# Graph layer with a soft-selected feed-forward: exponents in other batches, another order of loads, plain products and first sets, residual sums in GpSimd's last chunk

### What is the reference?

```python
# x 1354x256, adj 1354x1354 (0 or 1), positions 128x256, value_weight 128x256x256
def gnn(x, adj, W_self, b_self, W_nb, b_nb, W_comb, b_comb):
    mask = (adj > 0).astype(x.dtype)
    deg = jnp.sum(mask, axis=1, keepdims=True)
    agg = mask @ x / jnp.maximum(deg, 1.0)
    combined = jnp.concatenate([x @ W_self + b_self, agg @ W_nb + b_nb], axis=-1)
    return jax.nn.relu(combined @ W_comb + b_comb)

def ffn(x, positions, scales, value_weight, out_W, out_b):
    distances = jnp.linalg.norm(x[:, :, None, :] - positions[None, None, :, :], axis=-1)
    attn = jax.nn.softmax(scales / (distances + 0.1), axis=-1)
    return jnp.einsum('btn,btd,nde->bte', attn, x, value_weight) @ out_W.T + out_b

x = x + gnn(layernorm(x), adj, ...)
x = x + ffn(layernorm(x)[None], ...)[0]
```

### What was edited?

The loads of the features move to the head of SyncE's queue, and the four weight loads to ScalarE's. The batches of exponents become tiles 0 to 4, 5 to 7, 8 to 9 and 10 (from 0 to 2, 3 to 6, 7 to 8, 9 and 10), at other places of the lists. The first chunk's plain products of tiles 0 and 1 stand together at step 8, in two PSUM banks, and that of tile 2 behind the tile loop. The ramp takes both chunks of sets 0 and 1 before sets 2 and 3, and the split of the second chunk's values moves into the tile loop. The eleven residual sums of GpSimd all move to its last chunk.

```diff
@@ -52,7 +52,7 @@
-RAMP = ((0, 0), (1, 0), (2, 0), (1, 1), (0, 1), (3, 0), (2, 1), (3, 1))
+RAMP = ((0, 0), (1, 0), (0, 1), (1, 1), (2, 0), (3, 0), (2, 1), (3, 1))
@@ -252,6 +252,7 @@
         plain_bank = bank[7]
+        first_plain_bank = [bank[7], bank[6], bank[7]]
@@ -305,14 +306,10 @@
             for dst, src, signal in (
-                    (w_self, W_self.rearrange("(p k) o -> p k o", k=K), w_self_in),
-                    (w_nb, W_nb.rearrange("(p k) o -> p k o", k=K), w_nb_in),
-                    (w_comb[:, 0], W_comb[0:D, :].rearrange("(p k) o -> p k o", k=K), w_comb_in[0]),
-                    (w_comb[:, 1], W_comb[D:2 * D, :].rearrange("(p k) o -> p k o", k=K), w_comb_in[1]),
+                    (x_sb[:, groups[0]], x_v[:, groups[0]], x_in[0]),
+                    (x_sb[:, groups[1]], x_v[:, groups[1]], x_in[1]),
                     (b_cols[:, 0], b_self.rearrange("(p k) -> p k", k=K), b_cols_in),
                     (b_cols[:, 1], b_nb.rearrange("(p k) -> p k", k=K), b_cols_in),
-                    (x_sb[:, groups[0]], x_v[:, groups[0]], x_in[0]),
-                    (x_sb[:, groups[1]], x_v[:, groups[1]], x_in[1]),
                     (pos[:], positions, pos_in),
@@ -442,30 +439,30 @@
                     low_turned(s - 1)
-                if s in (6, 8, 10):
+                if s in (6, 8):
                     low_tokens((s - 6) // 2)
...
                     mix_tokens((s - 5) // 2)
-                if s == LAST:
+                if s == 8:
                     pool.wait_ge(v_in[1], 16)
                     mix_experts(1)
+                if s == LAST:
+                    pool.wait_ge(v_hi_raw, 2)
+                    low_raw(1)
+                    pool.wait_ge(v_hi_mix, 2)
+                    low_mix(1)
                 pool.wait_ge(scale2, s + 1)
...
+            low_tokens(SETS - 2)
             low_turned(LAST)
             mix_tokens(SETS - 1)
-            pool.wait_ge(v_hi_raw, 2)
-            low_raw(1)
             low_tokens(SETS - 1)
-            pool.wait_ge(v_hi_mix, 2)
-            low_mix(1)
...
             mix_experts(2)
-            for t in range(4):
-                residual(t)
             pool.wait_ge(v_hi_raw, 3)
@@ -473,8 +470,6 @@
                 add_plain(t).then_inc(plain_added, 1)
-            for t in range(4, LAST - 1):
-                residual(t)
             base = steps[0]
@@ -516,10 +511,12 @@
                 add_plain(t).then_inc(plain_added, 1)
-            residual(LAST - 1)
-            residual(LAST)
+            for t in range(2):
+                residual(t)
             pool.wait_ge(plain_scaled, FINAL * PLAIN)
             add_plain(2).then_inc(plain_added, 1)
+            for t in range(2, TILES):
+                residual(t)
@@ -567,6 +564,11 @@
+            act.dma_start(w_self, W_self.rearrange("(p k) o -> p k o", k=K)).then_inc(w_self_in, 16)
+            act.dma_start(w_nb, W_nb.rearrange("(p k) o -> p k o", k=K)).then_inc(w_nb_in, 16)
+            for w in range(2):
+                act.dma_start(w_comb[:, w], W_comb[w * D:(w + 1) * D, :].rearrange("(p k) o -> p k o", k=K))\
+                   .then_inc(w_comb_in[w], 16)
             act.wait_ge(consts_made, 3)
@@ -651,7 +653,7 @@
                 nc.scalar.activation(neg_max[0:r, a:b], peak[0:r, a:b], ACT.Copy, scale=-1.0).then_inc(negated, 1)
-                act.wait_ge(negated, (3, 7, 9, 10, 11).index(b) + 1)
+                act.wait_ge(negated, (5, 8, 10, 11).index(b) + 1)
                 for t in range(a, b):
@@ -667,8 +669,8 @@
-            def scale_plain(to, t, cols):
-                src = plain_bank.rearrange("p (j n c) -> p n j c", j=2, n=PAIR)
+            def scale_plain(to, t, cols, bank=plain_bank):
+                src = bank.rearrange("p (j n c) -> p n j c", j=2, n=PAIR)
                 for e in range(PAIR):
@@ -677,20 +679,33 @@
                 act.wait_ge(attn_made, t + 1)
-                scale_plain(plain_acc[:, t], t, lambda e: attn[:, t, e:e + 1])
+                scale_plain(plain_acc[:, t], t, lambda e: attn[:, t, e:e + 1], first_plain_bank[t])
             for s in range(TILES):
+                r = rows(s)
+
+                def deviation():
+                    act.wait_ge(moments2, s + 1)
+                    nc.scalar.activation(std[0:r, s:s + 1], mv[0:r, s, 1:2], ACT.Sqrt, bias=eps[0:r]).then_inc(std2, 1)
+
+                if s == 8:
+                    deviation()
                 if s + 2 < TILES:
...
                     high_mixed_tokens((s - 6) // 2)
+                if s == LAST:
+                    act.wait_ge(v_in[1], 16)
+                    act.wait_ge(agg, TILES)
+                    high_raw(1)
+                    act.wait_ge(v_mixed, 2)
+                    high_mix(1)
+                if s != 8:
+                    deviation()
                 if s >= 2:
                     distances(s - 2)
-                r = rows(s)
-                act.wait_ge(moments2, s + 1)
-                nc.scalar.activation(std[0:r, s:s + 1], mv[0:r, s, 1:2], ACT.Sqrt, bias=eps[0:r]).then_inc(std2, 1)
                 act.wait_ge(scale2, s + 1)
@@ -698,35 +713,27 @@
                       .then_inc(weights_act, 1)
-                if s == 6:
-                    exponents(0, 3)
                 if s == 7:
-                    for t in range(3):
+                    exponents(0, 5)
+                if s == 9:
+                    for t in range(5):
                         weights(t)
-                if s == 9:
-                    exponents(3, 7)
+                    first_plain(0)
+                    first_plain(1)
                 if s == 10:
-                    for t in range(3, 7):
-                        weights(t)
-                if s >= 8:
-                    first_plain(s - 8)
-
-            act.wait_ge(v_in[1], 16)
-            act.wait_ge(agg, TILES)
-            high_raw(1)
-            act.wait_ge(v_mixed, 2)
-            high_mix(1)
+                    first_plain(2)
+
+            exponents(5, 8)
+            for t in range(5, 8):
+                weights(t)
             distances(9)
-            exponents(7, 9)
             turned_tokens(LAST)
-            weights(7)
-            weights(8)
             high_mixed_tokens(SETS - 1)
             distances(10)
-            exponents(9, 10)
+            exponents(8, 10)
             exponents(10, 11)
-            weights(9)
-            weights(10)
+            for t in range(8, TILES):
+                weights(t)
@@ -953,34 +960,33 @@
                     squares(s - 2)
+                if s >= 8:
+                    interactions(s - 3)
                 dve.wait_ge(std2, s + 1)
...
                                                ALU.mult, ALU.mult).then_inc(scale2, 1)
-                if s >= 3:
+                if 3 <= s < 8:
                     interactions(s - 3)
...
                     make_mask(s + 4)
-                if s == 7:
-                    for t in range(3):
+                if s == 8:
+                    for t in range(5):
                         invert_total(t)
-                if s == 10:
-                    for t in range(3, 7):
-                        invert_total(t)
             squares(9)
+            ramp_set(0)
             interactions(8)
-            ramp_set(0)
-            invert_total(7)
-            invert_total(8)
+            for t in range(5, 8):
+                invert_total(t)
+            ramp_set(1)
+            ramp_set(2)
+            squares(10)
             interactions(9)
-            ramp_set(1)
-            squares(10)
-            ramp_set(2)
+            ramp_set(3)
             interactions(10)
-            ramp_set(3)
-            invert_total(9)
-            invert_total(10)
+            for t in range(8, TILES):
+                invert_total(t)
             for n in range(4, 8):
@@ -1132,14 +1138,14 @@
-            def plain_products(t, b, ks=range(K)):
+            def plain_products(t, b, ks=range(K), dst=plain_bank):
                 for k in ks:
...
                     vl = v_lo[b][:, 2 * k:2 * k + 2].rearrange("p j n c -> p (j n c)")
-                    nc.tensor.matmul(plain_bank, hi, vh, start=(k == 0), stop=False)
-                    nc.tensor.matmul(plain_bank, hi, vl, start=False, stop=False)
-                    last = nc.tensor.matmul(plain_bank, lo, vh, start=False, stop=(k == K - 1))
+                    nc.tensor.matmul(dst, hi, vh, start=(k == 0), stop=False)
+                    nc.tensor.matmul(dst, hi, vl, start=False, stop=False)
+                    last = nc.tensor.matmul(dst, lo, vh, start=False, stop=(k == K - 1))
                 if k == K - 1:
@@ -1198,14 +1204,12 @@
                     last.then_inc(weights_turned, 1)
-                if s >= 8:
+                if s == 8:
                     pe.wait_ge(v_made, 1)
-                    pe.wait_ge(xT2_lo, s - 7)
-                    if s == 8:
-                        pe.wait_ge(weights_act, 7)
-                    else:
```

(14 more changed lines are left out.)

### What does the profiler show before the change?

How to read it: one execution, slowest core, us unless ns; L and a number is a source line. 1 busy time by engine, 2 the same in 40 slices (tenths; PEclk the granted TensorE clock), 3 DMA queues, 4 the chain that set the end, 5 groups by cost and what they waited for, 6 DMA issues and landing times.

```text
span 1036.7 us, 20514 instructions
## 1 busy us (share of the span) xinstructions
PE 1006.6 (97%) x7183; PEld 940.5 (91%) x7183; DVE 911.0 (88%) x1282; ACT 358.8 (35%) x746; POOL 772.9 (75%) x671
## 2 busy tenths in 40 slices
PE   8988789999999999999999999999999999999996
PEld 7887689999999999999999999999999999999995
DVE  6876779999999999999999999999999999999996
ACT  3577323333323333323333323333323333323321
POOL 4534598777788777788777788777778777778763
PEclk9998899999999999999999999999999999999999
DMA  7410011011111111111011111001111101111001
GB/s 244 161 64 1 21 41 40 22 39 40 40 40 40 26 35 40 40 40 40 26 35 40 40 40 40 32 28 40 40 40 40 37 23 40 40 40 40 20 1 54
DMA packets 23572, 45.65 MB, mean 44 GB/s; under 512 B 1830, under 2 KB 5306, under 8 KB 23556
## 3 DMA queue, kind: packets, MB, share of 16 engines
q1 hardware_dynamic: 23556, 45.44, 14.1%
HBM read 44.05 MB, written 1.39 MB: 44 GB/s over the span
## 4 chain that ended last, share of the span: by engine, by line
PE 89%; DVE 5%; ACT 2%; POOL 1%; issue 1%; DMA 0%; SPq 0%; ACTq 0%; DVEq 0%; POOLq 0%
PE ps L1158 20%; PE ps L1160 20%; PE ps L1159 20%; PE ps L1140 8%; PE ps L1141 8%; PE ps L1142 8%; DVE normed L900 1%; PE ps L1281 1%; DVE attn L933 1%; PE ps L1105 1%; PE ps L1107 0%; PE ps L1106 0%; DMA x_sb<-in_x_dram 0%; DVE normed L998 0%; DVE x_sb L947 0%
## 5 line engine op out<-in xcount | busy, mean ns | idle before, releaser
L900 DVE SCALAR_TENSOR_TENSOR skip<-ps,attn_cur,skip 128x640 f32<-128x640 f32 x496 | 404.1, 877 | 37.6 <-PE ps L1160 37.6
L900 DVE SCALAR_TENSOR_TENSOR normed<-ps,attn_cur,normed 128x640 f32<-128x640 f32 x496 | 399.3, 875 | 37.8 <-PE ps L1160 37.8
L673 ACT ACTIVATE adj_sb<-ps,attn_cur 128x256 f32<-128x256 f32 x374 | 157.4, 472 | 599.4 <-PE ps L1142 590.9
L398 POOL TENSOR_TENSOR early<-early,adj_sb 128x512 f32<-128x512 f32 x189 | 232.9, 1233 | 165.9 <-ACT adj_sb L673 165.9
L1158 PE MATMUL ps<-y_hi,t_hi 128*128 128x256 f32 x896 | 253.7, 283 | 4.8 <-POOL y_lo L394 4.3
L1158 PE MATMUL ps<-v_hi,t_hi 128*128 128x256 f32 x896 | 253.5, 283 | 1.1 <-DVE skip L900 0.9
L1160 PE MATMUL ps<-y_hi,t_lo 128*128 128x256 f32 x896 | 253.1, 283 | 0.0
L1159 PE MATMUL ps<-y_lo,t_hi 128*128 128x256 f32 x896 | 252.5, 282 | 0.0
L1159 PE MATMUL ps<-v_lo,t_hi 128*128 128x256 f32 x896 | 252.3, 282 | 0.0
L1160 PE MATMUL ps<-v_hi,t_lo 128*128 128x256 f32 x896 | 251.9, 281 | 0.0
L1158 PEld LDWEIGHTS ps<-y_hi,t_hi 128*128 128x128 f32 x896 | 169.9, 190 | 10.9 <-POOL y_lo L394 4.5
(11 more groups left out here) (149 smaller groups left out, 1364.6 us busy)
## 6 DMA issues: line engine op xcount, KB each, us to landing
v_raw<-_L_ffn_value_weight_dram SPq DMA_DIRECT2D x64, 512.0 KB, 3.7
adj_sb<-in_adj_dram SPq DMA_DIRECT2D x10, 677.0 KB, 4.1
x_sb<-in_x_dram SPq DMA_DIRECT2D x2, 512.0 KB, 5.2
out_dram<-b_rep SPq DMA_DIRECT2D x7, 128.0 KB, 1.7
early<-in_L_gnn_W_comb_dram SPq DMA_DIRECT2D x2, 256.0 KB, 3.7
adj_sb<-in_adj_dram SPq DMA_DIRECT2D x1, 391.4 KB
out_dram<-bias_bc SPq DMA_DIRECT2D x3, 128.0 KB, 1.7
early<-in_L_gnn_W_self_dram SPq DMA_DIRECT2D x1, 256.0 KB, 2.8
```

What stands on the lines that cost most here:

```text
L398: return nc.gpsimd.tensor_tensor(plain_acc[:, t], plain_acc[:, t], scaled[t], ALU.add)
L673: last = nc.scalar.activation(to[:, e].rearrange("p (j c) -> p j c", j=2), src[:, e], ACT.Copy, scale=cols(e))
L900: return nc.vector.scalar_tensor_tensor(a, five_at(q, h, e, r), scalar(r, t, e), a, ALU.mult, ALU.add)
```

### How fast was the old version?

| | |
|---|---|
| time, median of 3 | 1039.9 us (1038.94 to 1042.03) |
| profiled execution: time, span | 1038.45 us, 1036.7 us |
| TensorE busy | 1006.6 us (97%) |
| VectorE busy | 911.0 us (88%) |
| GpSimd busy | 772.9 us (75%) |
| ScalarE busy | 358.8 us (35%) |
| granted TensorE clock, mean | 0.989 |

### Did it help?

The kernel needs nearly the same time, 0.19% less.

| | before | after |
|---|---|---|
| time, median of 12 | 1040.44 us (1038.75 to 1042.39) | 1039.03 us (1037.18 to 1040.64) |
| ratio to before, 95% interval | | 0.9981 [0.9972, 0.9990] |
| profiled execution: time, span | 1038.45, 1036.7 us | 1040.46, 1038.7 us |

The change gave 0.2%. The two profiled executions lie at opposite ends of their kernels' spreads, so the traces alone say 2.0 us slower. They tell where the time went; the medians tell how much.

A forecast was written before the change was run, and what follows sets the result against it. Only the part before TensorE saturates, from about 140 us, was taken to allow gain, through its idle and low clock. Gains of 2, 2.6 and 4.3 us (8.9) less 1.4 left 7.5 us: 1032.4 us, within 1025.5 to 1038.0.

The forecast's parts named there:

- The front: Kernel start: the feature load, now first issue on its queue instead of behind six, was to gain 2 us.
- what comes back later: Last two tiles' exponents holding up the fifth set, and residual sums before GpSimd's final sums: 1.4 us lost, guessed.
- Table loads: ScalarE's chain: four exponent batches instead of five need five table loads instead of seven, gaining 2.6 us.
- the low part: Second chunk's values: low part made inside the tile loop, so the 4.3 us wait on it goes.
- slower case: Ramp stays limited by VectorE's adds, clock 0.76 holds 20 us more, costing 4.8 us: 1044.7 us; chance of slower 0.06.

### Why was the prediction wrong?

The kernel gained 1.4 us in the medians (0.9981 [0.9972, 0.9990]) where 7.5 us were forecast, and 1039.03 us lie above the range of 1025.5 to 1038.0. Two steps failed. The front, the load of the features, was counted as 2 us of gain, and VectorE's first moments started 2.1 us later. And the 1.4 us allowed for what comes back later were 8.3 us in the traces. The main cause is the second: the 6.3 us of lead that the new order really had by the fourth set of the ramp were given back. The largest single piece is one scaling of a plain product that still stands behind the last exponents in ScalarE's list: with that alone moved ahead of them the kernel took 1033.54 us, 0.9931 of before.

**The front: minus 2 us was forecast, plus 2.1 us came.** The prediction counted the issues ahead of the features, and took the features to be what VectorE waits for, since the chain showed their load. But VectorE's list spreads the bias columns before it takes the moments. Before, the columns had landed at 6.4 us and the features at 8.3, so the chain could not show the columns. The change put the columns behind 1 MB of features, and they landed at 9.63 us. With the columns loaded first the moments started at 7.07 us, 3.35 us earlier than in the changed kernel, and the time fell to 0.9957 of before. With all loads as before they started at 8.75 us, and the time was 0.9975, with an interval that overlaps that of the changed kernel. So the sign of this step was wrong, and what it cost at the end is less sure: 2.5 us by the one run, 0.6 us by the other. The Trainium skill's page "DMA: Bandwidth & Descriptors", section "Queues, rings and completion order", says that descriptors on each DMA engine are consumed in ring order. The trace agrees: 1 KB of columns took 7.3 us from issue to landing behind the features, and 2.9 to 3.1 us ahead of them.

**Table loads and the low part: both came.** ScalarE loads five tables where it loaded seven, 1.28 us each, and TensorE's wait of 4.3 us on the low part is gone. By the fourth set the kernel led by 6.3 us although it had started 2.1 us late, so 8.4 us were gained where 6.9 were counted. Of them 5.4 us were there at the first set, where the table loads were to give 2.6, and 3.0 us came between the first and the fourth, where the wait had stood that was to give 4.3. The plain products were also made earlier, and no run takes these edits one by one, so which of them gave how much is not shown.

**What comes back: 1.4 us was guessed for the last exponents and the residual sums, and the traces show 4.8 us in the ramp and 3.5 us in the tail.** Of the ramp's, 1.9 us are lost ahead of the fifth set, which in VectorE's list stands behind the last tile's distances and exponents; that item was foreseen. Another 2.9 us go between the fifth and the sixth (8.11 us apart instead of 5.18; 7.10 to 7.78 us in the three other kernels that left the scaling where it was). There TensorE needs a plain product's bank, which ScalarE empties only after the last tile's exponents. It stood idle 3.7 us and came back at a granted clock of 0.50, which of its two levels is 1.2 GHz. Before, the same wait was 1.1 us, as the sets came later, and the clock was 1.00. With the scaling moved the two sets are 3.25 us apart, which also takes away 1.9 us that the kernel before lost there. Dummy products in the idle kept the clock and brought 2.55 us of the 4.86 us that moving the scaling brings between the two sets (1035.53 us with the dummies, 0.9946 of before). The prediction had a low clock in its slower case, but as one that lasts for 20 us more; in fact the clock from 100 to 120 us rose (0.91 instead of 0.76), and the loss was in a few microseconds after one wait.

**The tail.** All eleven residual sums now stand ahead of GpSimd's final sums. These start 2.1 us later in the trace than before, though TensorE's last products end 1.5 us earlier, so they are 3.6 us later against them. VectorE's own final sums then run beside other GpSimd work than before, and they took 625 ns instead of 453. TensorE idled 3.7 us instead of 2.7, and its closing products ran at clock 0.50 to 0.52 for some 6 us. With the residual sums back where they were the tail, from the last-but-one set to the last add, was 20.5 us as before instead of 24.0, and the kernel took 0.9967 of before. In the medians this piece is 0.0014, 1.5 us, with overlapping intervals; 3.5 us is what the profiled execution lost. In the traces it repeats: all five kernels with the late residual sums show the long final sums (4.0 to 4.1 us for the seven) and tails of 22.5 to 24.1 us, the three others 3.0 us and 20.5 to 21.8 us. The Trainium skill's page "SBUF — State Buffer", section "SBUF: two separate sides", says that a VectorE operation with two SBUF inputs and a GpSimd operation that reads SBUF lock one another out of a shared port pair. The trace fits, for the longest pair of VectorE's sums (1.54 us from 1015.12 us) has a GpSimd add of 128x512 beside it, but VectorE's shorter sums of before also had GpSimd adds beside them, so which overlap costs was not shown.

**Sums.** In the traces: 2.1 us late, 8.4 gained, 4.8 lost in the ramp, nothing from there to the last chunk, 3.5 lost in the tail: 2.0 us slower, as the spans are (1036.7 and 1038.7). The medians say 1.4 us faster, since the profiled execution of before lies at the low end of its kernel's times and that of after at the high end. With all three repairs (columns first, scaling moved, residual sums back) the kernel took 0.9919 of before, a smaller gain than the 0.9893 to which they add up, and hardly more than the moved scaling gave alone (0.9931); why is open.

### What carries over to other kernels?

The chain names only what came last: before a load is moved ahead, read in the waiting engine's list what else it wants first, and put small loads that are wanted early ahead of the big ones. Before the gain of an earlier stage is credited, follow it to the next engine that works through a list, and look for an operation there that stands behind something late; here moving one scaling was worth more than the whole change. A short idle of TensorE can cost twice, once as the wait and once as the products after it, so price both.

### What was not expected of the hardware?

Fourteen products that nobody reads, in an idle of 3.7 us, made the kernel about 0.35% faster than the same kernel without them (0.9946 against 0.9981 of before), because the products behind them kept the full clock: a product every 0.23 us instead of every 0.43 us. The clock does not follow from the idle's length alone. With the bias columns first, the same place had an idle of 3.8 us, and the products behind it still ran at 0.23 us a step for 1.3 us before the clock fell (0.50 from 118 to 120 us). Ahead of the next plain product TensorE idled 2.9 us in both kernels; before, that product still ran at 0.23 us a step and the clock fell behind it (0.60 from 133 to 136 us), after, it ran at 0.43 us a step from its first.
